# Layer 0, slots without key scores: the dense piece stands between maxima units 2 and 3, and the first half batch takes Silu in one step

**Profile.** One profiled execution on the slowest core, in us unless ns is written; L12 is line 12 of the kernel. 1 busy time (PEld: TensorE's weight loads), 2 busy tenths in 40 slices (PEclk: granted clock), 3 DMA queues, 4 the chain that ended last, 5 costly groups with the idle time before them and its releaser, 6 DMA issues. The chain is left out here.

```text
span 1134.3 us, 25150 instructions
## 1 busy us (share of the span) xinstructions
PE 1074.4 (95%) x7622; PEld 663.1 (58%) x7622; DVE 703.4 (62%) x2448; ACT 655.0 (58%) x1336; POOL 451.4 (40%) x521
## 2 busy tenths in 40 slices
PE   6889999999999999999889789999999999999997
PEld 3456666666666656664565545555555555555576
DVE  6776656655556666663349756656556656565648
ACT  4315455555445454547444757777877777787730
POOL 4222222312222000000220057777777777777620
PEclk9799999999999999999999989999999999999999
DMA  7501031113111120102011567584647646578277
GB/s 246 109 11 26 12 53 31 32 32 53 32 32 32 29 47 20 27 2 58 27 55 48 139 151 235 168 249 133 218 143 249 190 134 205 179 224 266 91 294 290
DMA packets 81789, 129.66 MB, mean 114 GB/s; under 512 B 32884, under 2 KB 53109, under 8 KB 81142
## 3 DMA queue, kind: packets, MB, share of 16 engines
q1 hardware_dynamic: 61852, 77.13, 24.5%
q0 software_dynamic: 15360, 47.21, 12.9%
q10 hardware_dynamic: 4448, 3.72, 1.0%
HBM read 97.57 MB, written 30.05 MB: 113 GB/s over the span
## 5 line engine op out<-in xcount | busy, mean ns | idle before, releaser
L703 DVE CUSTOM_DVE_ANT_0 a_masked<-a_ps_s,a_mask 128x512 bf16<-128x512 f32 (+3 forms) x512 | 229.9, 487 | 164.3 <-PE a_ps_s L866 159.8
L616 ACT ACTIVATE a_probs<-a_ps_e 128x512 f32<-128x512 f32 (+1 forms) x384 | 188.1, 526 | 122.0 <-PE a_ps_e L887 120.6
L1907 PE MATMUL e_ps_gu<-e_w_gu,e_xT 128*64 x640 | 208.4, 469 | 2.5 <-ACT e_s_gu L1720 1.6
L1907 PE MATMUL e_ps_gu<-e_s_gu,e_xT 128*64 128x352 f32 x640 | 208.4, 469 | 0.0
L188 POOL DMA_INDIRECT yn<-rows,inv x160 | 159.2, 995 | 118.7 <-DVE inv L1439 59.8
L1681 POOL DMA_INDIRECT y<-e_y,dst x160 | 163.9, 1025 | 59.1 <-issue 28.9
L1932 PE MATMUL e_ps_y<-e_w_d,e_hT 88*64 x640 | 151.5, 379 | 0.9 <-DVE e_hT L1797 0.9
L1932 PE MATMUL e_ps_y<-e_s_d,e_hT 88*64 88x256 f32 x640 | 151.5, 379 | 0.0
L884 PE MATMUL a_ps_e<-a_qT,a_kT 75*128 75x512 bf16 (+3 forms) x512 | 140.8, 303 | 2.1 <-ACT a_probs L616 1.8
L866 PE MATMUL a_ps_s<-a_kT,a_qT 72*128 72x512 bf16 (+3 forms) x512 | 132.3, 303 | 10.4 <-DVE a_headmax L703 8.2
L1907 PEld LDWEIGHTS e_ps_gu<-e_w_gu,e_xT 128*64 128x64 f32 x640 | 81.7, 137 | 92.0 <-issue 89.4
(11 more groups left out here) (255 smaller groups left out, 1881.6 us busy)
## 6 DMA issues: line engine op xcount, KB each, us to landing
e_w_gu<-e_gu SPq DMA_DIRECT2D x64, 352.0 KB
e_w_d<-e_down SPq DMA_DIRECT2D x64, 176.0 KB
a_qT<-qk_parts SPq DMA_DIRECT2D x45, 192.0 KB
e_w_gu<-y SPq DMA_DIRECT2D x8, 768.0 KB
qk_parts<-a_stage SPq DMA_DIRECT2D x16, 256.0 KB, 2.6
qkv<-y SPq DMA_DIRECT2D x12, 256.0 KB
e_w_d<-y SPq DMA_DIRECT2D x4, 768.0 KB
yn<-rows,inv POOLq DMA_INDIRECT x160, 4.0
```

The source lines that it names most:

```text
L616: nc.scalar.activation(probs[:, i % HKV, UCOL[u]:UCOL[u + 1]], ps_e[:, (i * 3 + u) % 2, 0:w], ACT.Exp, scale=SCALE0).then_inc(exp_done, 1)
L703: ins = V.tensor_tensor_reduce(masked[:, n % 2, c:c + w], ps_s[:, n % 2, c:c + w], mask[:, T - w:T], 1.0, -3e38, ALU.add, ALU.max, headmax ...
L1907: ins = nc.tensor.matmul(ps_gu[r * SEG:(r + 1) * SEG, j % 2, 0:2 * INTER1], xT[:, j // 2 % 2, j % 2, k * P + r * SEG:k * P + (r + 1) * SEG ...
```

**Starting point.**

| | us |
|---|---|
| median of three runs | 1136.79 |
| the profiled execution's own time, and its span | 1136.12, 1134.3 |
| TensorE matmuls busy over the span | 1074.4 (95%) |
| VectorE, ScalarE, GpSimd busy | 703.4, 655.0, 451.4 |
| 47.6 to 61.0 us: matmuls, VectorE, ScalarE busy; granted clock | 12.36, 9.24, 4.19; 0.69 |
| 61.0 to 76.4 us: the same | 12.52, 12.72, 2.37; 1.00 |
| 76.4 to 88.2 us: the same | 9.73, 6.56, 2.43; 1.00 |
| first gate pass on VectorE, second, Tanh on ScalarE (one) | 0.416, 0.484, 0.473 |

**Computes.**

```python
def layer0_ffn(xn):                       # xn: 2048 x 256
    x = fwht(xn * SU_ug) / SCALE
    x_up   = x @ W_up.T   * (Wscale_ug[:INTER] * SCALE)     # INTER = 1024
    x_gate = x @ W_gate.T * (Wscale_ug[INTER:] * SCALE)
    x = silu(x_gate) * x_up
    x = fwht(x * SU_dp) / SCALE
    return x @ W_down.T * (Wscale_dp * SCALE)

xn = layernorm(x)
x = x + layer0_attention(xn) + layer0_ffn(xn)
xn = layernorm(x)
x = x + layer1_attention(xn) + layer1_experts(xn)
```

**Patch.** In slots without key scores (`s < 12`) TensorE issues the dense piece between `max_scores(s, 1)` and `max_scores(s, 2)`, and so also ahead of the slot's transposes and projections. In the other slots its place is as before. For the first half batch (`n == 0`) ScalarE computes Silu of the scaled gate in one activation in place of Tanh, and VectorE makes one pass in place of two. A one-column Silu ahead of the slots, and a one-column Exp behind the last of these pieces, load ScalarE's tables there.

```diff
--- before.py
+++ after.py
@@ -587,10 +587,17 @@
                 if n * NI0 + i >= 2:
 
                     act.wait_ge(h_ready, n * NI0 + i - 1)
+                if n == 0:
+                    nc.scalar.activation(th[:, i % 2, :], dense_bank(n, i)[:, 0:HALF], ACT.Silu,
+                                         scale=ws_ug[:, 1, i:i + 1]).then_inc(th_ready, 1)
+                    if i == NI0 - 1:
+                        nc.scalar.activation(warm[:, :], ident[:, 0:1], ACT.Exp)
+                    return
                 nc.scalar.activation(th[:, i % 2, :], dense_bank(n, i)[:, 0:HALF], ACT.Tanh,
                                      scale=half_g[:, i:i + 1]).then_inc(th_ready, 1)
 
             act.wait_ge(half_ready, 1)
+            nc.scalar.activation(warm[:, :], ident[:, 0:1], ACT.Silu)
             for s in range(END):
                 n, c = ffn_at(s - 1)
                 if n is not None and c < NI0:
@@ -720,12 +727,16 @@
             def gate(n, i):
                 dve.wait_ge(th_ready, n * NI0 + i + 1)
                 ps = dense_bank(n, i)
+                if n == 0:
+                    V.scalar_tensor_tensor(hT[:, i, :], ps[:, HALF:2 * HALF], ws_ug[:, 0, i:i + 1],
+                                           th[:, i % 2, :], ALU.mult, ALU.mult).then_inc(h_ready, 1)
+                    return
                 V.scalar_tensor_tensor(th[:, i % 2, :], th[:, i % 2, :], 1.0, ps[:, 0:HALF],
                                        ALU.add, ALU.mult).then_inc(g_ready, 1)
                 if n and i == 0:
 
                     dve.wait_ge(down_ready, n * 2)
-                dve.wait_ge(g_ready, n * NI0 + i + 1)
+                dve.wait_ge(g_ready, (n - 1) * NI0 + i + 1)
                 V.scalar_tensor_tensor(hT[:, i, :], ps[:, HALF:2 * HALF], half_gu[:, i:i + 1],
                                        th[:, i % 2, :], ALU.mult, ALU.mult).then_inc(h_ready, 1)
 
@@ -963,6 +974,14 @@
                 if part:
                     ins.then_inc(down_ready, 1)
 
+            def dense(s):
+                n, c = ffn_at(s)
+                if n is not None:
+                    if c < NI0:
+                        gate_up(n, c)
+                    else:
+                        down(n, (c - NI0) // 2, (c - NI0) % 2)
+
             for s in range(END):
                 i = s - LAG
                 keys, maxima = 0 <= i < HEADS, s < HEADS
@@ -980,6 +999,8 @@
                     transpose_y(y)
                 if keys:
                     key_scores(i, 2)
+                if i < 0:
+                    dense(s)
                 if maxima:
                     max_scores(s, 2)
                 f = front_at(s, 1)
@@ -991,12 +1012,8 @@
                 f = front_at(s, 3)
                 if f is not None:
                     project(f)
-                n, c = ffn_at(s)
-                if n is not None:
-                    if c < NI0:
-                        gate_up(n, c)
-                    else:
-                        down(n, (c - NI0) // 2, (c - NI0) % 2)
+                if i >= 0:
+                    dense(s)
                 if s % HKV == 0 and s and s // HKV <= STEPS:
                     transpose_max(s // HKV - 1)
```

**Predicted.** TensorE passes the time on, with gaps in the eleven slots without key scores, and is busy nearly throughout behind them. 1.3 + 2.2 + 0.6 - 0.5 = 3.6 us less gives 1133.2 us, range 1129.8 to 1136.8.

**Effect.** The edit saved 0.62% of the run time.

In nine runs of each kernel the changed kernel took 1129.55 us (median; 1126.25 to 1132.86) and the kernel before 1136.79 us (1133.46 to 1142.5). The ratio is 0.9938, with a 95% interval of 0.9918 to 0.9959: 7.0 us less, between 4.7 and 9.3.

What follows compares the result with a forecast made beforehand.

Steps and rivals of the forecast that it cites:

- about 2.2 us less in slots 1 to 3: Slots 1 to 3: a transpose or projection behind unit 3 covers the new bank wait, saving about 2.2 us, 1.42 included.
- the wait of 1.42 us: TensorE's single wait just before the ten maxima waits that start at 47.6 us; counted within the saving in slots 1 to 3.
- The plain slots: Slots without key scores, transpose or projection: each takes 2.81 us instead of 3.07, 0.26 less, five times, 1.3 us.
- The new wait, for the bank of unit 3: In plain slots, the next slot's unit 2 starts 0.81 us after unit 3's start; only unit 1 runs meanwhile.
- The gain in slot 10: Slot 10: a transpose or projection behind unit 3 covers the new bank wait, about 0.6 us less.
- the loss in slot 11 behind the addition: Slot 11: the second down projection comes up before VectorE has added the first, about 0.5 us lost.
- The saved VectorE pass lies beside this path: First half batch: the VectorE pass Silu saves lies beside TensorE's path through the slots; no term in the sum.
- The wait for the last gate: Slot 9: TensorE waits for the last gate as before; no gain or loss counted.
- The table loads: ScalarE: both loads fall into its idle time; an exposed load of over 1 us was part of the slower case, about 1139 us.

**Why the prediction was too small.**

**The main cause.** The change gains in two ways, and the prediction saw one. The dense piece fills TensorE's waits for VectorE: at full clock the twelve slots take 37.84 us in the new order and 41.76 in the old, 3.9 us less (the old order's figure is from the kernel with TensorE's gaps filled). And it shortens or removes a stretch at 1.2 GHz at their beginning, in which the old order ran slots 0 to 2: 13.6 us at low clock in the kernel before's profile, 0 and 6.1 in the two of the changed kernel. That stretch made the old order's slots take 45.85 us in place of 41.76, 4.1 us more. It was tested apart: with the old order kept and TensorE's gaps ahead of and in slots 0 to 3 filled with matmuls whose result nobody reads, the clock stayed at 1.00 and the kernel became 3.5 us faster (ratio 0.9969, 0.9950 to 0.9988). On the same chip the whole change gave 5.8 us (0.9949, 0.9930 to 0.9968), in the first comparison 7.0. Taking off the order's 3.9 us leaves an estimate of 1.9 to 3.1 us for the clock: less than 4.1, which fits that the changed kernel still falls to 1.2 GHz in some runs, at a price of 1.8 us (39.61 against 37.84). The estimate is loose: the interval of the 5.8 us, 3.6 to 8.0, would also allow nothing for the clock. So it is shown that the low stretch cost the old order some 3.5 us; how much of that the change takes back in a usual run is not. That the new order shortens the stretch rests on five profiles: the clock was low for 13.6 us in the kernel before and 10.2 with Silu alone put into its order; for 0 and 6.8 us in the changed kernel and 3.4 in the new order without Silu.

**The step that failed** is the term "about 2.2 us less in slots 1 to 3". It was a sum of waits taken away, in a stretch whose mean granted clock was only 0.69 (47.6 to 61 us), and it left the clock out, as if it were the same in both orders. In the profiles compared the term was 6.0 (16.36 to 10.36). With the clock at 1.00 in both orders it was 2.15 (12.51 to 10.36), so the 3.85 us between are the clock's. That 2.15 meets the forecast is in part luck: the wait of 1.42 us in it was read at the low clock, and at full clock the old order's was 1.92. The whole sum of the forecast, 3.6 us, stands beside 3.9 at full clock. The measured 1129.55 us lay just below the range, whose lower end allowed for a gain of 7.0 us.

**The plain slots.** The new wait, for the bank of unit 3, was worked out at 0.81 us and the slot at 2.81: measured 0.80 and 2.81. Slots 4 to 8 gained 1.8 us where 1.3 was forecast, because slot 4, behind slot 3's projection, has no such wait (about 2.3 us long).

**Slots 9 to 11.** The gain in slot 10 and the loss in slot 11 behind the addition were forecast at 0.6 and 0.5 us: measured 0.5 and 0.4, with slot 9 at 3.93 for 3.85; the three together are unchanged.

**"The saved VectorE pass lies beside this path"** was right for the old order and wrong for the new. Silu put into the old order alone changed nothing that could be measured (ratio 0.9999, 0.9974 to 1.0024). In the new order TensorE's next slot waits for VectorE's last reductions of this one; where VectorE also folds weights, the longer gate makes them late (a wait of 1.00 us at slot 5). The wait for the last gate, ahead of slot 9's down projection, was 1.26 us with the longer gate and 0.80 with Silu. The new order without Silu was 4.1 us faster than the kernel before, and from slot 2 on its slots took 1.7 us more than the whole change's; whole runs don't resolve that part.

**The table loads** took 1.28 us each and lay in ScalarE's idle time, as forecast. The Trainium skill, "ScalarE: Activation LUTs", section "What ACT_TABLE_LOAD costs", gives about 1283 ns for the load and some 1380 ns of drain on top; the trace agrees with the first, and shows no drain ahead of the activation that follows, which begins at 44.58 us, 0.01 us behind the end of the load from 43.29.

**What stays open.** Why the clock fell at 42 us in some profiles and not in others. The changed kernel's two profiles idled alike ahead of slot 0 (2.68 and 2.60 us), and it fell in one of them. Why it comes back earlier in the new order is open too. A dense piece that runs in slot 1 in place of a wait would fit the changed kernel's second profile, but not that of the new order without Silu, where the clock was back at 43.9 us, before that piece began at 45.53. The return was not tested apart from the fall.

**What to carry to other kernels.**

When a change removes waits on TensorE, look up the granted clock of the stretch first: if it is low there, the waits taken away may be worth more than their sum, because the matmuls between them speed up too. Filling such gaps with matmuls nobody reads is a cheap way to weigh that part alone. When a producer is moved to the end of a round, recompute what its consumer waits for: work on VectorE that was off the path, like the second gate pass here, may come to lie on it.

**What the runs showed of the hardware.**

Added matmuls can make a kernel faster: three of about 0.9 us and seven of about 0.45, in TensorE's gaps ahead of and in slots 0 to 3 of the old order, took 3.5 us off the time (ratio 0.9969, 0.9950 to 0.9988). With the first three alone the clock fell some 5 us later, behind three waits of 0.72, 0.41 and 1.92 us, and the time was not measurably different (ratio 0.9987, 0.9963 to 1.0011). The Trainium skill, "TensorE: Matmul & The Clock Gate", section "HAM oscillation — how this bites in real kernels", tells of waits for DMA between bursts of matmuls that send the clock down, so that the next burst starts at half rate. The trace agrees where the clock fell, with a dense piece of 3.41 us in place of 1.78; but here the waits were for other engines, and behind 2.68 us of waiting the changed kernel's clock once stayed up.

The runs of one kernel differ along with the clock. Among 23 runs of the kernel before, those with a mean granted clock of 0.982 to 0.985 took 1135.56 to 1140.27 us, and those of 0.988 to 0.991 took 1130.86 to 1136.09. Low stretches outside these slots come and go as well: one at 550 us stands in the profile of the kernel before and not in the changed kernel's first. A single profile of each kernel (8.0 us apart in these slots) therefore says more than the medians bear out (5.8 and 7.0).
